# Residual rows in buffers of their own, and group 0's outputs ahead of one value job

### Which function is being tuned?

```python
z_l, z_g, v = h @ W_lang.T, h @ W_grav.T, h @ W_V.T
zn  = z_l / maximum(norm(z_l), EPS)
A_l = maximum(zn @ zn.T, 0) * not_eye
d2  = maximum(sq + sq.T - 2 * z_g @ z_g.T, 0)        # sq: squared norms of z_g
A_g = exp(-d2 / (2 * sigma**2)) * not_eye
K_l, K_g = (A * adj / maximum((A * adj).sum(-1), EPS) for A in (A_l, A_g))
K   = w_l * K_l + (1 - w_l) * K_g
x   = layernorm(x + (K @ v) @ W_O.T)
```

### Which lines change?

The residual rows get SBUF buffers of their own (2 MB in all). The space comes from c_hi and c_lo, which now lie in the high and low parts of W_O; the c jobs have read these by then. Both row loads leave ScalarE's queue and stand, without a wait, at the end of SP's first series of loads. TensorE takes the four outputs of group 0 ahead of v(1,1), and the banks of v(1,1), v(1,2) and the two halves of v(1,3) change places; the wait for lang0 and masked_T of group 1 goes from v(1,2) to v(1,1).

```diff
-              ("v", 1, 1), ("out", 0, 0), ("out", 0, 1), ("out", 0, 2), ("out", 0, 3), ("v", 1, 2),
+              ("out", 0, 0), ("out", 0, 1), ("out", 0, 2), ("out", 0, 3), ("v", 1, 1), ("v", 1, 2),
...
-                 ("v", 0, 3): gram_banks[1], ("v", 1, 0): ring_banks[0], ("v", 1, 1): gram_banks[0],
-                 ("v", 1, 2): ring_banks[1], ("v", 1, 3, 0): gram_banks[0][:, 0:HALF],
-                 ("v", 1, 3, 1): ring_banks[1][:, 0:HALF],
+                 ("v", 0, 3): gram_banks[1], ("v", 1, 0): ring_banks[0], ("v", 1, 1): ring_banks[1],
+                 ("v", 1, 2): gram_banks[0], ("v", 1, 3, 0): ring_banks[1][:, 0:HALF],
+                 ("v", 1, 3, 1): gram_banks[0][:, 0:HALF],
...
-        BEFORE_IN_BANK = {("v", 1, 1): ("v", 0, 2), ("v", 1, 3, 0): ("v", 1, 1), ("v", 1, 3, 1): ("v", 1, 2)}
+        BEFORE_IN_BANK = {("v", 1, 2): ("v", 0, 2), ("v", 1, 3, 0): ("v", 1, 1), ("v", 1, 3, 1): ("v", 1, 2)}
...
-        rows = [w_two[:, 2:4, :, :, :].rearrange("p c h w e -> p (c h) (w e)"), stage[1]]
+        rows = [sb(f"rows{i}", [P, TILES, D]) for i in range(GROUPS)]
...
-        c_hi, c_lo = sb("c_hi", [P, DC, D], F32R), sb("c_lo", [P, DC, D], F32R)
+        c_hi, c_lo = w_hi[OUT], w_lo[OUT]
...
+            for g in range(GROUPS):
+                sp.dma_start(rows[g][:, :, :], x_rows[g].rearrange("t p d -> p t d")).then_inc(rows_loaded[g], 16)
+
             def store_norms(g, w):
...
-                if name == ("v", 1, 2):
+                if name == ("v", 1, 1):
                     pe.wait_ge(lang0_ready, 2)
                     pe.wait_ge(masked_T_ready, 2)
...
             v_job(("v", 1, 0))
-            v_job(("v", 1, 1))
             out_pair(0, 0)
             out_pair(0, 2)
+            v_job(("v", 1, 1))
             v_job(("v", 1, 2))
...
-            def load_rows():
-
-                for m in (1, 2, 3, 4):
-                    act.wait_ge(s_lo_ready[m], 2)
-                act.dma_start(rows[0], x_rows[0].rearrange("t p d -> p t d")).then_inc(rows_loaded[0], 16)
-                act.wait_ge(h_lo_ready[1], DC)
-                act.wait_ge(t_sum_ready[1], 2)
-                act.wait_ge(t_sum_ready[3], 2)
-                act.dma_start(rows[1][:, :, :], x_rows[1].rearrange("t p d -> p t d")).then_inc(rows_loaded[1], 16)
...
             s_part(4, LANG)
-            load_rows()
             z12(0)
```

### What does the profiler show before the change?

How to read it: one execution, slowest core, us unless ns; L and a number is a source line. 1 busy time by engine, 2 the same in 40 slices (tenths; PEclk the granted TensorE clock), 3 DMA queues, 4 the chain that set the end, 5 groups by cost and what they waited for, 6 DMA issues and landing times.

```text
span 110.6 us, 2210 instructions; the slowest of 8 cores (107.4 to 110.6 us)
## 1 busy us (share of the span) xinstructions
PE 93.8 (85%) x646; PEld 74.7 (68%) x646; DVE 66.8 (60%) x143; ACT 54.7 (49%) x106; POOL 19.3 (17%) x42
## 2 busy tenths in 40 slices
PE   6998999999999999999999999994029976959900
PEld 6985668888888888898887988882017752706700
DVE  1445897999999998979650020077020378887160
ACT  2623998775999998100024208500029240276740
POOL 3000020003930000011800000007100000738420
PEclk9999999999999999999999999999965699999995
DMA  1989999980000000001489820200020402122663
GB/s 46 226 219 263 358 293 324 333 247 2 0 0 0 0 6 0 0 6 38 79 210 213 176 101 20 36 0 1 13 37 0 142 1 51 44 98 96 256 213 105
DMA packets 8508, 11.76 MB, mean 106 GB/s; under 512 B 2224, under 2 KB 3504, under 8 KB 8496
## 3 DMA queue, kind: packets, MB, share of 16 engines
q1 hardware_dynamic: 7008, 9.13, 29.1%
q10 hardware_dynamic: 1488, 2.49, 8.9%
HBM read 9.50 MB, written 2.11 MB: 105 GB/s over the span
## 4 chain that ended last, share of the span: by engine, by line
DMA 35%; PE 31%; DVE 10%; issue 8%; SPq 4%; ACT 4%; POOL 3%; DVEq 1%; POOLq 1%; ACTq 0%
DMA cols_dram<-cols 14%; PE ring L428 11%; DMA cols_dram<-norm 9%; PE gram L428 7%; DMA spread<-cols_dram 6%; DMA w_two<-w_pairs 6%; PE aux L428 4%; PE spare_bank L428 4%; SPq L301 3%; DVE zT L995 2%; POOL rstd L382 2%; PE gram L564 1%; PE ring L564 1%; DVE att_T L1087 1%; PE spare_bank L577 1%
## 5 line engine op out<-in xcount | busy, mean ns | idle before, releaser
L564 PE MATMUL ring<-c_hi,hT_hi 128*128 128x512 f32 (+1 forms) x20 | 8.7, 434 | 6.5 <-DVE dist L1034 6.5
L731 ACT ACTIVATE expd<-dist,exp_bias,scal 128x64 f32<-128x64 f32 x8 | 2.9, 429 | 15.7 <-DVE dist L1034 15.7
L564 PEld LDWEIGHTS ring<-c_hi,hT_hi 128*128 128x128 f32 x20 | 4.3, 215 | 8.5 <-issue 7.7
L382 POOL TENSOR_TENSOR rstd<-moments,minus_half 128x1 f32<-128x1 f32 (+1 forms) x7 | 5.0, 720 | 20.7 <-DVE moments L1109 20.5
L564 PE MATMUL ring<-c_lo,hT_hi 128*128 128x512 f32 (+1 forms) x20 | 8.3, 417 | 0.0
L564 PE MATMUL ring<-c_hi,hT_lo 128*128 128x512 f32 (+1 forms) x20 | 8.3, 416 | 0.0
L1042 DVE TENSOR_TENSOR att<-lang,spread 128x256 f32<-128x256 f32 x2 | 1.2, 623 | 11.6 <-DMA spread<-cols_dram 11.6
L428 PE MATMUL ring<-hT_hi,w_hi 128*128 128x512 f32 x20 | 7.8, 398 | 0.1
L428 PE MATMUL ring<-hT_lo,w_hi 128*128 128x512 f32 x20 | 7.6, 390 | 0.0
L428 PE MATMUL ring<-hT_hi,w_lo 128*128 128x512 f32 x20 | 7.6, 390 | 0.0
L366 POOL TENSOR_TENSOR exp_bias<-norm,exponent_scale 128x4 f32<-128x4 f32 x2 | 0.9, 452 | 37.0 <-DVE norm L1029 37.0
(11 more groups left out here) (198 smaller groups left out, 253.3 us busy)
## 6 DMA issues: line engine op xcount, KB each, us to landing
stage<-xT SPq DMA_DIRECT2D x7, 256.0 KB, 8.6
zT<-w_v SPq DMA_DIRECT2D x4, 256.0 KB, 8.6
zT<-wT_o SPq DMA_DIRECT2D x4, 256.0 KB, 9.0
w_two<-w_pairs SPq DMA_DIRECT2D x2, 512.0 KB, 11.2
w_two<-x ACTq DMA_DIRECT2D x1, 1024.0 KB, 10.5
stage<-x ACTq DMA_DIRECT2D x1, 1024.0 KB, 16.1
out<-w_two SPq DMA_DIRECT2D x4, 256.0 KB, 2.1
w_two<-w_pairs SPq DMA_DIRECT2D x3, 256.0 KB, 7.6
```

The costliest lines, as they stand in the source:

```text
L382: pool.tensor_tensor(rstd[:, i:i + n], moments[:, i:i + n, 1], minus_half[:, 0:n], ALU.pow).then_inc(rstd_ready, n)
L564: last = pe.matmul(bank(name), a[g][:, c, tile], b[:, c, cols_], start=(c == 0 and n == 0), stop=(c == DC - 1 and n == 2))
L731: act.activation(expd[:, t, :], dist[:, t, :], ACT.Exp, bias=exp_bias[g][:, t:t + 1], scale=scal[:, 7:8]).then_inc(exp_ready, 1)
```

### What were the times without the change?

| what | value |
|---|---|
| time, median of 3 runs | 111.2 us (109.72 to 111.28) |
| time of the profiled execution | 112.14 us |
| span of its slowest core (core 7) | 110.6 us (all cores: 107.4 to 110.6) |
| PE busy | 93.8 us (85%) |
| PE weight load busy | 74.7 us (68%) |
| DVE busy | 66.8 us (60%) |
| ACT busy | 54.7 us (49%) |
| POOL busy | 19.3 us (17%) |
| chain that ended last | DMA 35%, PE 31%, DVE 10%, issue 8%, others less |
| DMA moved | 11.76 MB in 8508 packets |

### What did the forecast say?

Bound by small transfers, not compute: about 9 us earlier behind the norms, 6.8 us left with v(1,1) on the path, likeliest 6.4 with possible half clock; predicted 104.8 us, range 102.3 to 107.8.

### Faster or slower?

The kernel now needs 4.3% less time.

The changed kernel took 106.03 us (median of 4 runs, 105.01 to 106.36), the kernel before 110.69 us (4 runs, 109.72 to 111.28). The ratio is 0.957, with a 95% interval of 0.946 to 0.968: about 4.7 us faster.

The account below looks back on a forecast made before the run.

Parts of the forecast that it names:

- the small transfers set the time: Group 0's norms through DRAM, sharing DMA engines with the row loads: cols store 11.3 to about 4.6 us, everything behind about 9 us earlier.
- the row loads do no harm at the end of SyncE's first series of loads: DMA engines idle long before 49 us; otherwise late weights and adjacency starve TensorE near 35 us, time about 112 us.
- the value job v(1,1) behind group 0's outputs costs 2.7 us on the path: v(1,1), formerly filling part of TensorE's wait, adds 2.7 us; out(1,0) at 90.8 instead of 97.6 us.
- the clock: After TensorE's idle of about 4.3 us before group 0's outputs, some of v(1,1) may run at half clock, up to 2.7 us.
- its likeliest sum: Total gain forecast over the whole kernel: 4 to 7 us, likeliest 6.4 us.
- The 13.0 us tail: Stretch from group 1's first output, out(1,0), to the end: stays 13.0 us.
- the 6.8 that the prediction had without the clock: Gain at out(1,0), 90.8 instead of 97.6 us, kept to the end by an unchanged tail: 6.8 us.

### Why was the prediction nearly right, and the step that missed?

The main cause of the measured outcome (110.69 to 106.03 us, ratio 0.957) is that the two 1 MB row loads no longer run together with the small stores and read-backs of group 0, the first half of a core's graphs: the DMA engines were busy for 0.82 and 0.70 of the two stretches from 54 to 66 us before, and for 0.23 and 0.11 in a later profile of the changed kernel. Two runs show it from both sides. With the loads moved and TensorE's order left as it was, the kernel took 103.49 us against 109.99 before; with the whole change in place and the same 2 MB loaded once more at the old moment, into memory that nobody reads, it took, on another chip, 116.84 us against 114.29 before, as with the new order and the loads as before (117.09).

- That the small transfers set the time: right. The prediction had the store of group 0's inverse norms fall from 11.33 to about 4.6 us, the language product of group 0 start at about 63 us and the transposed attention (kT) of group 0 come at 82.7. Measured: 5.45 us for the store (in that later profile), 63.69 and 82.8 us. Before, the store landed when the second load did (67.3 and 67.4 us), and so it was with the loads put back. The Trainium skill, page DMA: Bandwidth & Descriptors, section Issuing engines are not separate DMA queues, says that transfers from ScalarE and SyncE end on the same 16 engines and interleave; the 2 KB store from SyncE's queue that took 11.33 us beside ScalarE's two loads agrees.
- That the row loads do no harm at the end of SyncE's first series of loads: right. TensorE had 34.85 us of work in the first 36 us, against 34.44 before.
- That the value job v(1,1) behind group 0's outputs costs 2.7 us on the path: the direction was right, the size not settled. From the first of group 0's outputs to the first of group 1 it took 5.37 us before (92.27 to 97.64), and 7.55 us (82.61 to 90.16) in the changed kernel with 12 extra matmuls in TensorE's wait, which kept its clock at 1.00. At the end less was seen: that kernel took 104.26 us, the one with only the loads moved 103.49, 0.8 us less, and their ranges overlap. Without v(1,1) there TensorE met other waits: up to 0.72 us for kT of group 1 in five of eight cores, and 0.32 to 1.60 us for ScalarE ahead of group 1's third output, against at most 0.27.
- The term that was mis-sized is the clock. The prediction named it ("some of v(1,1) may run at half clock, up to 2.7 us") but counted only 0.4 us in its likeliest sum, and not at all on the four outputs. Measured: behind TensorE's idle of 5.1 us, estimated at 4.3, the granted clock was 0.50 from 84 to 88 us; the outputs took 3.69 us instead of 1.9, and v(1,1) 3.90 instead of 2.7, 3.0 us in all. Before, the clock had been as low behind a 6.5 us idle, but on a job that nothing on the path waited for. Giving TensorE 12 useless matmuls in that wait kept the clock at 1.00 and made the kernel 2.2 us faster (106.50 to 104.26 us). The Trainium skill, page Advanced Engine Details and Errata, section Clock Domains, says that the array's clock is gated to 1.2 GHz when it is idle; the fall to 0.50 behind the idle agrees with it.
- The 13.0 us tail: too long by 1.6. It took 11.4 us (93.39 to 104.8). Half of the 1.6 is TensorE's wait for ScalarE ahead of group 1's third output, 1.06 us before and 0.26 after: group 1's first output started 2.6 us later than forecast, and ScalarE was further ahead by then. The other half is the last store, which landed 2.1 us behind its issue instead of 2.9. This hid part of the clock's price: in the profiles 5.8 us are gained instead of the 6.8 that the prediction had without the clock. By the medians 4.7 us are gained instead of the 6.4 forecast; 0.5 of that difference is the kernel before itself, whose median is 110.69 us over four runs where the prediction started from 111.2.

The second half of the change, the new order of TensorE, worked against the first. With the order alone the kernel took 117.09 us against 114.29, and the whole change took 3.0 us more than the moved loads alone (106.50 against 103.49 us); the extra matmuls, which kept the clock up, gave 2.2 of these back. Before, v(1,1) filled the wait for kT; the change empties the wait, and pays for the job and for the clock behind it.

### What carries over to other kernels?

Large loads whose time is free belong where no small store and read-back stands on the critical path: look at the DMA share in the stretch of the small transfers, and compare a slow one with its twin elsewhere in the same kernel. A job that fills TensorE's wait can be worth more than its own length (here 3.0 us for a job of 2.7), since it also keeps the clock for what comes behind; moved behind the wait, it costs its length and the clock. Ask what stands behind an idle of TensorE: the same low clock was free where nothing waited for that job. When a change has two halves, time them apart, as one can hide what the other takes.

### What did the runs show of the hardware that was not expected?

- A 2 KB store issued beside two 1 MB loads of another engine's queue landed when the second load did: within 0.7 us of it in 23 of 24 core profiles. It took 11.33, 11.01 and 8.22 us in the slowest cores, and 2.2 to 5.6 us where no such load was in flight. Why it does not land sooner isn't shown.
- More matmuls made the kernel faster: 2.7 us of useless work in a wait, 2.2 us gained.
- The granted clock of a fully busy TensorE was not the same in all sessions. On one chip, where four variants of the changed kernel were profiled, it was 0.86 to 0.91 from 36 to 64 us, with TensorE busy for all 28 us, in each of the 8 cores; in the profiles of the result and in three on a second chip it was 1.00. The kernel before took 114.29 us on the first chip, against 110.69 us in the result and 109.99 on the second. Each chip was measured in one session, so that it is the chip and not the moment isn't shown; it is the reason why only kernels of one chip are compared above.
